# Graph network on one core: padding of the edge buckets, and where stored tile sums are added up

**Trace summary.** How to read it: one execution, slowest core, us unless ns; L and a number is a source line. 1 busy time by engine, 2 the same in 40 slices (tenths; PEclk the granted TensorE clock), 3 DMA queues, 4 the chain that set the end, 5 groups by cost and what they waited for, 6 DMA issues and landing times. The chain is left out here.

```text
span 17808.2 us, 278833 instructions
## 1 busy us (share of the span) xinstructions
PE 12813.9 (72%) x66958; PEld 9647.9 (54%) x66958; DVE 9818.6 (55%) x20096; ACT 6540.2 (37%) x20075; POOL 12603.0 (71%) x13236
## 2 busy tenths in 40 slices
PE   5777777766899999999799999999963333333335
PEld 3555555554666666666466666666643333333332
DVE  7554444444566666666366666666634444444443
ACT  0222222222566666666366666666620000000000
POOL 3777777777777777777377777777737777777772
PEclk7555555555666666666666666666655555555555
DMA  1222222222333333333622222222262222222225
GB/s 62 81 84 86 86 86 86 86 86 77 54 53 53 52 53 53 53 53 53 84 50 50 49 50 50 50 50 50 50 65 61 61 61 61 61 61 61 61 60 50
DMA packets 2041412, 1109.15 MB, mean 62 GB/s; under 512 B 1738942, under 2 KB 1912400, under 8 KB 2037648
## 3 DMA queue, kind: packets, MB, share of 16 engines
q0 software_dynamic: 474288, 561.20, 16.2%
q1 hardware_dynamic: 1567044, 547.00, 14.2%
HBM read 755.67 MB, written 351.12 MB: 62 GB/s over the span
## 5 line engine op out<-in xcount | busy, mean ns | idle before, releaser
L982 POOL DMA_INDIRECT xs_c<-table,at_c x6656 | 6282.7, 944 | 2326.9 <-issue 1991.3
L1060 PE MATMUL ps<-w_part_c,hid_c 97*128 97x320 bf16 x19968 | 4657.5, 408 | 632.4 <-DVE prod_c L1107 602.2
L1316 POOL DMA_INDIRECT ys<-table,at x3328 | 3164.9, 951 | 1256.1 <-issue 898.1
L627 POOL DMA_INDIRECT rec_sorted<-rec,to x3125 | 3027.1, 969 | 1049.5 <-issue 945.1
L1060 PEld LDWEIGHTS ps<-w_part_c,hid_c 97*128 97x128 bf16 x19968 | 2495.5, 130 | 2195.1 <-DVE prod_c L1107 684.2
L1107 DVE TENSOR_TENSOR prod_c<-ps,xs_c 128x640 f32<-128x640 f32 x3328 | 2606.5, 820 | 1611.7 <-DMA xs_c<-table,at_c 1274.3
L1359 PE MATMUL ps<-msg,owns 128*128 128x16 f32 x6656 | 1558.9, 375 | 2680.6 <-ACT sums_sb L1343 2643.6
L1359 PEld LDWEIGHTS ps<-msg,owns 128*128 128x128 f32 x6656 | 1481.9, 328 | 2758.5 <-ACT sums_sb L1343 1392.1
L1072 PEld LDWEIGHTS ps<-msg_c,owns_c 128*128 128x128 f32 x13312 | 2362.7, 261 | 410.2 <-DVE msg_c L1122 124.5
L1115 DVE TENSOR_REDUCE msg_c<-prod_c 128x40 f32<-128x640 f32 (+1 forms) x3328 | 2555.5, 810 | 0.0
L1072 PE MATMUL ps<-msg_c,owns_c 128*128 128x29 f32 (+1 forms) x13312 | 2271.4, 314 | 145.6 <-DVE msg_c L1122 90.1
(11 more groups left out here) (230 smaller groups left out, 10477.8 us busy)
## 6 DMA issues: line engine op xcount, KB each, us to landing
recs_c<-rec_sorted SPq DMA_DIRECT2D x3328, 85.0 KB
xs_c<-table,at_c POOLq DMA_INDIRECT x6656
in<-in_ea SPq DMA_DIRECT2D x125, 600.0 KB
ys<-table,at POOLq DMA_INDIRECT x3328
rec_sorted<-rec,to POOLq DMA_INDIRECT x3125
part<-sums SPq DMA_DIRECT2D x16, 1664.0 KB
sums<-sums_c SPq DMA_DIRECT2D x832, 29.0 KB
part<-sums SPq DMA_DIRECT2D x8, 3016.0 KB
```

The costliest lines, as they stand in the source:

```text
L627: nc.gpsimd.indirect_dma_start(out=rec_rows, out_offset=bass.IndirectOffsetOnAxis(ap=to[:, s, k:k + 1], axis=0), in_=rec[:, s, k, :], in_o ...
L982: nc.gpsimd.indirect_dma_start(out=xs[:, slot, t, :], out_offset=None, in_=tab_d, in_offset=bass.IndirectOffsetOnAxis(ap=at[:, slot, t:t + ...
L1060: last = nc.tensor.matmul(ps[:, 2 + t, 0:320], hid[:, n[1] % 2, t, part // 2, :], w_part[:, part, :], start=(part == 0), stop=(part == 2))
L1316: nc.gpsimd.indirect_dma_start(out=ys[:, slot, t, :], out_offset=None, in_=tab_d, in_offset=bass.IndirectOffsetOnAxis(ap=at[:, slot, t:t + ...
```

**Old kernel.**

| | before |
|---|---|
| time, median of 3 | 17800.72 us |
| span of the profiled execution | 17808.2 us |
| GpSimd busy | 12603.0 us (71%) |
| TensorE busy (matmul) | 12813.9 us (72%), modelled |
| VectorE busy | 9818.6 us (55%) |
| ScalarE busy | 6540.2 us (37%) |
| DMA | 1109.15 MB, mean 62 GB/s |

**Task.**

```python
# layer 0, first convolution (the second is like it, with the result of the first)
w = relu(edge_attr_48 @ w1 + b1) @ w2 + b2            # 320 weights per edge
msg_s = einsum('ei,eij->ej', h[dst], w[:, :256])
msg_v = einsum('ei,eij,ec->ejc', h[dst], w[:, 256:], direction(edge_attr_3))
out = segment_mean(concat([msg_s, msg_v]), src)        # 16 + 12 columns; then batch norm
# layer 1
m = silu(einsum('ei,ej,ijh->eh', h[dst], edge_attr_8, W_msg_tp)) @ W_msg_lin
agg = segment_sum(m, src)                              # then the node update
```

**Change tried.** A unit becomes one tile: buckets are padded to 128 edges, and each tile's sum is stored by itself, so a group stores 4 sums and not 2. `reduce_units` gives way to a class that keeps a total in SBUF: once 128 groups have been stored, the pass itself reads their sums back in slices, one slice per ring turn (4 groups), multiplies them with the ownership matrix and adds the result to the total on VectorE. What is left (groups behind the last full 128) is added behind the pass. In the convolution passes bank 7 of PSUM is given to this, the tile sums use bank 6 alone (they alternated between 6 and 7), ScalarE evacuates them at the start of its step, and a group's records come with one DMA, where two brought them. Some scratch tiles in the first stage are shared or dropped.

```diff
-UNIT = 2
+UNIT = 1
 GU = GROUP // UNIT
...
-def walk(eng, step, groups):
+def walk(eng, step, groups, hook=None, slot_of_hook=0, slices=0):
...
+    starts = [(P // RING) * (c + 1) + 2 for c in range(groups // P)] if hook else []
+    def body(b, c=None):
         for slot in range(RING):
-            step((body, slot))
+            step((b, slot))
+            if c is not None and slot == slot_of_hook:
+                hook(c, b - starts[c])
+    def loop(a, b, c=None):
+        b = min(b, bodies - 2)
+        if a < b:
+            with eng.Fori(a, b) as i:
+                body(i, c)
+    for b in range(-2, 2):
+        body(b)
+    done = 2
+    for c, a in enumerate(starts):
+        loop(done, a)
+        loop(a, a + slices, c)
+        done = a + slices
+    loop(done, bodies)
+    for b in range(bodies - 2, bodies + 2):
+        body(b, next((c for c, a in enumerate(starts) if a <= b < a + slices), None))
...
-    K = max(k for k in range(1, P + 1) if G % k == 0)
-    CH = G // K
+    K = P
+    CH = -(-G // K)
...
+class Totals:
+    def __init__(self, nc, sh, sum_d, F, tot, tag):
+        self.sums = sum_d.rearrange("g l x -> g (l x)")
+        self.lc = 1 << ((512 // F).bit_length() - 1)
+        self.slices = P // self.lc
+        self.run = self.lc * GU * F
+    def in_pass(self, sbp, semp, sums_out, bank):
+        part = sbp(f"part{self.tag}", [P, lc, GU, F], F32)
+        def sync(sp, c, s):
+            for k in range(RING):
+                sp.wait_ge(sums_out[k], 16 * (P // RING) * (c + 1))
+            sp.wait_ge(added, c * slices + s + 1)
+            sp.dma_start(part[:, :, :, :].rearrange("k l u f -> k (l u f)"),
+                         self.sums[c * P:(c + 1) * P, bass.ds(s * run, run)]).then_inc(part_in, 16)
+        def tensor(pe, c, s):
+            pe.wait_ge(part_in, 16 * (c * slices) + 16 * s + 16)
+            for u in range(GU):
+                last = nc.tensor.matmul(ps_of(sh, bank, lc * F), sh.owner[:, c * GU + u, :], part[:, :, u, :],
+                                        start=(u == 0), stop=(u == GU - 1))
+            last.then_inc(part_used, 1)
+        def vector(dve, c, s):
+            dve.wait_ge(part_used, c * slices + s + 1)
+            here = self.tot[:, bass.ds(s * lc, lc), :]
+            nc.vector.tensor_tensor(here, here, ps_of(sh, bank, lc * F)..., ALU.add).then_inc(added, 1)
+    def behind(self, sbp, semp):
+        done = sh.G // P
+        R = sh.G - done * P
...
 # conv_pass, SyncE
-                    for u in range(GU):
-                        sp.dma_start(recs[:, slot, u * UNIT:(u + 1) * UNIT, :],
-                                     of_group[u, :, :, layer * SMALL:layer * SMALL + READ]).then_inc(rec_in[slot], 16)
+                    sp.dma_start(recs[:, slot], of_group[:, :, layer * SMALL:layer * SMALL + READ])\
+                      .then_inc(rec_in[slot], 16)
...
-            walk(sp, step, G)
+            walk(sp, step, G, lambda c, s: add_sync(sp, c, s), 0, totals.slices)
 # conv_pass, TensorE
-                    if exists(n, -3, G):
-                        pe.wait_ge(sums_ready, count(n, -3))
+                    if exists(n, -2, G):
+                        pe.wait_ge(sums_ready, count(n, -2))
...
-                            last = nc.tensor.matmul(ps[:, 6 + half, u * F:(u + 1) * F], owns[:, half, t, :],
+                            last = nc.tensor.matmul(ps[:, 6, u * F:(u + 1) * F], owns[:, half, t, :],
                                                     msg[:, half, t, M - F:], start=(j == 0), stop=(j == UNIT - 1))
...
-            walk(pe, step, G)
+            walk(pe, step, G, lambda c, s: add_tensor(pe, c, s), 2, totals.slices)
 # conv_pass, VectorE
+            clear(dve)
...
-            walk(dve, step, G)
+            walk(dve, step, G, lambda c, s: add_vector(dve, c, s), 3, totals.slices)
```

More of the change, by code:

```diff
@@ L63, in used @@
     return moved(n, by)[0] * each + each
-def walk(eng, step, groups):
+def walk(eng, step, groups, hook=None, slot_of_hook=0, slices=0):
     bodies = groups // RING
-    for g in range(-2 * RING, 2 * RING):
-        step((g // RING, g % RING))
-    with eng.Fori(2, bodies - 2) as body:
+    starts = [(P // RING) * (c + 1) + 2 for c in range(groups // P)] if hook else []
+    def body(b, c=None):
         for slot in range(RING):
-            step((body, slot))
-    for g in range((bodies - 2) * RING, (bodies + 2) * RING):
-        step((g // RING, g % RING))
+            step((b, slot))
[16 more added lines that the diff above has]
+        body(b, next((c for c, a in enumerate(starts) if a <= b < a + slices), None))
 class Kept:
@@ L101, in gnn @@
     LAST = G * GU * UNIT * P - E - B * UNIT * P + P
-    assert UNIT == 2 and LAST >= P and B <= P
+    assert LAST >= P and B <= P
     rec_d = nc.dram_tensor("rec_sorted", (G, GU, P, UNIT * REC), F32, kind="Internal").ap()
@@ L179, in gnn @@
             pads_early = B // 5
-            pad = sbs("pad", [P, 2, REC], F32)
+            pad = sbs("pad", [P, UNIT, REC], F32)
             pad_to = sbs("pad_to", [P, B], U32)
@@ L186, in write_pads @@
                 nc.gpsimd.indirect_dma_start(
-                    out=rec_d.rearrange("g u p (j f) -> (g u p j) f", f=2 * REC),
+                    out=rec_d.rearrange("g u p (j f) -> (g u p j) f", f=UNIT * REC),
                     out_offset=bass.IndirectOffsetOnAxis(ap=pad_to[:, b:b + 1], axis=0),
@@ L202, in gnn @@
                 pick = sbp("pick", [P, 2 * P], BF16)
-                zb = sbp("zb", [P, 512], BF16)
+                zb = sbp("zb", [P, 448], BF16)
                 tri = sbp("tri", [P, P], F32)
@@ L372, in table_a @@
                         dve.wait_ge(x_in, 16)
-                        ln_before(link, x_sb, h_sb, lnv, lnt, sq_ready)
+                        ln_before(link, x_sb, h_sb, lnv, srci[0:B, 0:LOCAL * NS].bitcast(F32)
+                                  .rearrange("b (l f) -> b l f", f=NS), sq_ready)
                     def table_b():
@@ L411, in _ @@
                     for s in range(4):
-                        nc.vector.tensor_scalar(eq[:, s, :], bucket[:, :], iota_b[:, s:s + 1], None,
+                        nc.vector.tensor_scalar(eq[:, s, :], bucket[:, :], iota_p[:, s:s + 1], None,
                                                 ALU.is_equal).then_inc(eq_ready, 1)
@@ L421, in _ @@
                                     dve.wait_ge(eq_used, 4 * i + s - 3)
-                                    nc.vector.tensor_scalar(eq[:, s, :], bucket[:, :], iota_b[:, bass.ds(4 * i + s, 1)],
+                                    nc.vector.tensor_scalar(eq[:, s, :], bucket[:, :], iota_p[:, bass.ds(4 * i + s, 1)],
                                                             None, ALU.is_equal).then_inc(eq_ready, 1)
@@ L441, in _ @@
                     dve.wait_ge(starts_ready, 1)
-                    link(nc.vector.tensor_scalar(nb[:, 4:5], nb[:, 0:1], 0.5, None, ALU.mult))
+                    link(nc.vector.tensor_scalar(nb[:, 4:5], nb[:, 0:1], 1.0 / UNIT, None, ALU.mult))
                     floor_of(nb[:, 0:1], nb[:, 4:5], nbi[:, :], nb[:, 2:3])
@@ L691, in compare @@
                         c, w = sum(chunks[:n]), chunks[n]
-                        nc.vector.tensor_scalar(eq[:, s, 0:w], bucket[:, c:c + w], iota_b[:, bass.ds(b, 1)], None,
+                        nc.vector.tensor_scalar(eq[:, s, 0:w], bucket[:, c:c + w], iota_p[:, bass.ds(b, 1)], None,
                                                 ALU.is_equal).then_inc(eq_ready, 1)
@@ L753, in gnn, with totals @@
         sh.ident_b = ident_b
-        conv_pass(nc, sh, 0, w2_0, tab0_d, sum0_d)
-        nodes_0(nc, sh, sum0_d, tab1_d)
+        def totals(sum_d, F, tag):
+            return Totals(nc, sh, sum_d, F, whole.enter_context(nc.sbuf_tensor(f"tot{tag}", [B, P, F], F32)), tag)
+        t0 = totals(sum0_d, F0, 0)
+        conv_pass(nc, sh, 0, w2_0, tab0_d, sum0_d, t0)
+        nodes_0(nc, sh, t0, tab1_d)
         clear_spent()
-        conv_pass(nc, sh, 1, w2_1, tab1_d, sum1_d)
+        t1 = totals(sum1_d, NS, 1)
@@ L758, in gnn @@
+        conv_pass(nc, sh, 1, w2_1, tab1_d, sum1_d, t1)
         clear_spent()
[L759 to L784, removed]
+        nodes_1(nc, sh, t1, w_msg, tab2_d)
@@ new lines, in gnn @@
+        t2 = totals(sum2_d, NS, 2)
+        pass_2(nc, sh, tab2_d, sum2_d, t2)
+        nodes_2(nc, sh, t2, w_lin_t, w_upd, w_out, out)
+class Totals:
+    def __init__(self, nc, sh, sum_d, F, tot, tag):
+        self.nc, self.sh, self.F, self.tot, self.tag = nc, sh, F, tot, tag
+        self.sums = sum_d.rearrange("g l x -> g (l x)")
[3 more added lines that the diff above has]
+    def in_pass(self, sbp, semp, sums_out, bank):
+        nc, sh, F, lc, run, slices = self.nc, self.sh, self.F, self.lc, self.run, self.slices
+        part = sbp(f"part{self.tag}", [P, lc, GU, F], F32)
+        part_in, part_used, added = semp(f"part_in{self.tag}"), semp(f"part_used{self.tag}"), semp(f"added{self.tag}")
+        def sync(sp, c, s):
```

(86 more changed lines are left out.)

5 lines of the change are left out of this document (removed).

**Forecast.** GpSimd's indirect gathers were taken to set the pace in all three passes. Fewer gathers, shorter additions, slices and loops gave 17801 - 375 - 195 + 190 + 30 = about 17450 us, 8 times in 10 between 17260 and 17640.

**After the run.** New time over old: 0.9651, so faster.

| | before | after |
|---|---|---|
| time, median | 17799.51 us (4 runs, 17797.85 to 17809.66) | 17180.25 us (4 runs, 17175.49 to 17185.85) |
| ratio, 95% interval | | 0.9651 (0.9639 to 0.9663) |
| span of the profiled execution | 17808.2 us | 17176.3 us |
| GpSimd busy | 12603.0 us | 12332.6 us |
| TensorE busy, modelled | 12813.9 us | 12448.1 us |

A forecast was written before the change was run, and what follows sets the result against it.

The forecast's parts named there:

- GpSimd sets the pace: All three edge passes: gathers at 1.29 us (1.33 us in the last), 96 fewer per pass, saving about 375 us.
- The additions behind the passes shrink: Behind the three passes: additions standing alone, 265 us together, shrink to tails of about 30 + 20 + 20 us, saving about 195 us.
- About 2 us lost per slice, 190 us, and 30 us for more loops: Inside the passes: 96 slices lose about 2 us each, 190 us, and more loops with their edges add 30 us.
- The rows that the loss rested on: Profile rows of late records: a gather waits 6.35 us for its indices, so slice reads on the record queue endanger the pace.
- The way to the other side: Each slice delays a record load by 5 us, TensorE adds 3 us: 770 us, ending near 18030 us; slower: chance 0.05.

The follow-up runs named there:

- the four kernels: Changed kernel without slices (17256.03 us), padded to 256 (17603.38 us), with all additions behind the passes (17555.23 us), with each slice read three times (17453.00 us).
- the last two: Padding records name 128 different rows to gather instead of row 0: in the kernel before 17705.71 us, in the changed kernel 17128.67 us.

**Why the prediction was wrong: it charged the passes for work that fits beside the gathers.**

The prediction had the direction and the mechanism of the gain right, and it was 270 us short. The measured cause of the 619 us: 288 fewer gathers on GpSimd, which sets the pace (360 us); additions that moved from the gaps between and behind the passes, where they stood alone, into the passes, where they cost nothing measurable (222 us); and 56 us more in the passes, for which fewer groups of nothing but padding account (worth 39 us by the times of runs whose padding names many rows, 78 us by their traces). These parts are read from the two profiled executions, which are 632 us apart, with 6 us lost ahead of the first pass.

**GpSimd sets the pace: right.** A gather costs 944 ns (951 and 950 ns in the last pass) and 305 ns of issue in both kernels. 96 fewer per pass were expected to save 375 us and saved 360 us; the estimate had divided idle time that also held the gaps between the passes, 236 and 200 us of it.

**The additions behind the passes shrink: right.** 195 us were expected, 222 us measured (104, 57 and 61 us). With padding to 256 kept and the additions moved, the kernel took 0.9836 of the time before, 292 us less. With padding to 128 and all additions left behind the passes, read with more buffers than before, it took 0.9808, 342 us less. So each half is worth about half of the whole, and together they come to about what both give; the finer padding doubles the stored sums, and inside the passes adding them up goes unseen.

**"About 2 us lost per slice, 190 us, and 30 us for more loops": the step that failed.** The step took it that time on TensorE and on the queue of the record loads is time lost to the gathers. A slice takes that time, 5.1 us to land and 3.35 us of matmuls in one of them (2 us had been estimated, with each matmul counted as one record of the trace, where it leaves two), but it is not time lost. With slices GpSimd issued a gather every 1.24 us, without them every 1.25 us. With the slices left out altogether the kernel took 0.9637 of the time before, the change 0.9651: 25 us for all 96, within the uncertainty, and GpSimd's idle time in the passes was the same: 2005.6 us with slices and 2005.4 us without in the convolution passes, 1004.4 and 1006.7 us in the last. On the queue, what absorbs them is the lead of the records, which are asked for five groups ahead. With one read per slice no gather in the middle of a pass waited for its indices longer than 0.3 us; with every slice read three times some waited up to 6.7 us, and the kernel lost 180 us. So there is a margin, and one read lies inside it. On TensorE two things can absorb them: its granted clock was 0.84 in a stretch with slices and 0.70 in the same stretch with the slices left out; and in the last pass it is busy for only 39% of the time.

**The rows that the loss rested on weren't typical.** A record load that came late, and a gather that waited 6.35 us for its indices, were taken as a sign that the record queue had no slack. They stood in the last 140 us of a pass of some 4190 us. There, all groups are padding, and every gather reads row 0: 93% DMA share at 34 GB/s, where 30% at 50 GB/s is usual. In the middle of that pass no wait for indices exceeds 0.3 us. With padding records that name 128 different rows the kernel before became 121 us faster. So the same rows point to a gain that the prediction left out: empty groups fall from 27 to 14.5 per pass, and with them the waits. By the traces, padding that names many rows takes 108 us off the passes of the kernel before and 30 us off those of the changed one, so 78 us of the change's gain come from it, which is more than the 56 us that the passes gained beyond the gathers. By the times it is 619 - 580 = 39 us, with the rows spread in both kernels. Both sizes compare two sets of runs, and which is nearer stays open.

**The way to the other side** (8 us lost per slice, ending near 18030 us) needed even the record delay in full, and nothing of it that could be measured came. Three reads of each slice cost 1.9 us per slice on average, and 4.7 us in the last pass, where the margin is smallest.

What stays open: how much additional work on TensorE the convolution passes would stand, and how much of that the clock gives; the runs lengthened the read alone.

**What to carry to other kernels.**

Added work costs only what exceeds the slack of the engine and queue that get it, so ask of a stretch with the bottleneck's pace known whether that pace changes: count its instructions per us there. Take rows for a cost from the middle of a stage, and look at its edges by themselves; a wait at the end may have a cause that the rest of the stage hasn't. When idle time is divided by a count, take out the few long gaps between stages first; a list of waits with their longest shows them.

**What the runs showed of the hardware.**

Indirect gathers whose 128 rows are all one row are slow in the DMA engines. With rows of 112 bytes a group's four gathers kept the engines busy 93% of the time at 34 GB/s, and 28% at 50 GB/s once the padding named 128 different rows, everything else the same. In the last pass of the kernel before, with rows of 512 bytes, spreading them saved 59 us. In the first pass, with 64 bytes, the share rose as well (0.98 at 52 GB/s), but no gather was delayed.

TensorE's clock answers to added work: 0.84 granted with slices, 0.70 between them, in the same pass, and 0.70 in the first stretch too once the slices were left out. In most of the last pass (12900 to 16800 us), where TensorE was busy for 39% of the time with slices and 37% without, it was 0.52 and 0.50.

The last pass's gathers weren't equally long in all sets of runs: 950 ns on average in the changed kernel, and 967 to 972 ns in the four kernels that ran beside a kernel before of 17899 us on another chip than the last two (946 and 949 ns), with slices and without. That is 55 to 71 us over 3232 gathers, and the reason why times of different sets aren't set against each other here.
